# Where and when a natural-form copy of WK is loaded in an eight-core attention and FFN kernel

### What does this kernel compute?

```python
Q = x @ WQ.T + bQ                                   # x: (2, 4096, 2048) fp32
K = (x @ WK.T + bK).reshape(b, t, 4, 128)
V = (x @ WV.T + bV).reshape(b, t, 4, 128)
K = jnp.tile(K, (1, 1, 4, 1)).reshape(b, t, 2048)
V = jnp.tile(V, (1, 1, 4, 1)).reshape(b, t, 2048)
scores = einsum('btd,bsd->bts', Q, K)               # one softmax over all 2048 columns, causal
Z = (softmax(scores) / sqrt(128)) @ V
x = layernorm(x + Z @ proj)
g = (x @ gate_w.T) * gate_s                         # 5632 hidden columns
u = (x @ up_w.T) * up_s
x = layernorm(x + ((silu(g) * u) @ down_w.T) * down_s)
```

### What was edited?

`stg[5]` is no longer used. The first half of `wkn` (rows 0 and 1 of four) is loaded into its room as soon as the last key group of chunk 5 has been evacuated, in GpSimd's queue between the loads of chunks 6 and 7 of `x`. `stg[6]` is retired after the third value group of chunk 6 instead of after the fourth, and the fold that empties it for the last time issues the second half. The loads that stood before the last value groups of chunk 7 are gone. The order of the folds against the other work, and their number, stay the same.

```diff
         t_stg[b] = table[i] = P.ve(
             lambda e: e.tensor_add(dst, stg[b][:, 0, :], stg[b][:, 1, :]), [t1])
         stage(b)
+        if b == 6 and not use[6]:
+            load_wkn(1, t_stg[6])
...
+    t_wkn = [None, None]
+
+    def load_wkn(h, *waits):
+        t_wkn[h] = P.dma("gpsimd", lambda e: e.dma_start(
+            out=wkn[:, 2 * h:2 * h + 2, :], in_=wknd[:, 2 * h:2 * h + 2, :]), "wkn%d" % h, waits)
...
-    t_wkn = None
...
         if j == 5:
             retire(2)
-            use[5] = use[6] = True
-            stage(5, tk)
+            use[6] = True
             stage(6, tk)
...
         if j == 5:
             load_x(6, [t_kv[4], t_own[4], t_wq[14]])
+            load_wkn(0, tk)
             load_x(7, [t_kv[5], t_own[5]])
...
     v_group(6, 2, 1)
+    retire(6)
     turn_z(3)
     turn_ahead(2)
     folds(2)
     v_group(6, 3, 0)
-    retire(5, 6)
...
     v_group(7, 1, 0)
     turn_ahead(0)
     folds(1)
-    t_wkn = [P.dma("gpsimd", lambda e, h=h: e.dma_start(
-        out=wkn[:, 2 * h:2 * h + 2, :], in_=wknd[:, 2 * h:2 * h + 2, :]), "wkn%d" % h,
-        [t_stg[5], t_stg[6]]) for h in range(2)]
     v_group(7, 2, 1)
```

### What does the profiler show before the change?

One profiled execution on the slowest core, in us unless ns is written; L12 is line 12 of the kernel. 1 busy time (PEld: TensorE's weight loads), 2 busy tenths in 40 slices (PEclk: granted clock), 3 DMA queues, 4 the chain that ended last, 5 costly groups with the idle time before them and its releaser, 6 DMA issues.

```text
span 1314.1 us, 15247 instructions; the slowest of 8 cores (1308.0 to 1314.1 us)
## 1 busy us (share of the span) xinstructions
PE 1265.9 (96%) x6304; PEld 591.9 (45%) x6304; DVE 327.3 (25%) x527; ACT 174.8 (13%) x265; POOL 72.8 (6%) x138
## 2 busy tenths in 40 slices
PE   4999999969999999999999999999999999999997
PEld 1444445534444444444444444444444444444443
DVE  0034433634776111011101110111010031040435
ACT  0100002213555101110111011101110000000001
POOL 2110010000000000000100000000000000000000
PEclk9999999979999999999999999999999999999999
DMA  9999996661966455453984354443403446474544
GB/s 146 171 253 275 234 249 160 165 156 65 172 233 172 72 90 89 72 96 65 161 144 79 66 90 70 77 84 65 84 13 96 81 80 137 72 152 81 112 123 190
DMA packets 33460, 164.00 MB, mean 125 GB/s; under 512 B 3952, under 2 KB 4080, under 8 KB 20208
## 3 DMA queue, kind: packets, MB, share of 16 engines
q0 software_dynamic: 19296, 94.38, 43.4%
q1 hardware_dynamic: 13808, 67.30, 15.6%
q10 hardware_dynamic: 288, 1.34, 0.3%
HBM read 240.61 MB, written 16.78 MB: 196 GB/s over the span
## 4 chain that ended last, share of the span: by engine, by line
PE 93%; DMA 4%; DVE 1%; issue 1%; ACT 0%; POOL 0%; DVEq 0%; ACTq 0%; POOLq 0%; SPq 0%
PE pb L684 46%; PE pb L856 23%; PE pb L297 8%; PE pb L292 5%; PE pb L489 2%; PE pb L562 2%; PE pb L604 2%; DMA wk<-wkd 1%; DMA stg<-prd 1%; DMA xch<-xT 1%; PE pb L355 1%; PE pb L340 1%; PE pb L495 1%; PE pb L442 1%; PE pb L535 1%
## 5 line engine op out<-in xcount | busy, mean ns | idle before, releaser
L684 PE MATMUL pb<-x1T,gu 128*128 128x512 bf16 x2816 | 609.1, 379 | 0.0
L684 PEld LDWEIGHTS pb<-x1T,gu 128*128 128x128 bf16 x2816 | 275.3, 98 | 331.1
L856 PE MATMUL pb<-dT,hT 128*128 128x512 bf16 (+2 forms) x1436 | 304.3, 375 | 0.4 <-DVE hT L702 0.4
L856 PEld LDWEIGHTS pb<-dT,hT 128*128 128x128 bf16 x1436 | 140.1, 98 | 164.8 <-issue 0.9
L702 DVE SCALAR_TENSOR_TENSOR hT<-pb,usc,sil 128x512 bf16<-128x512 f32 x88 | 66.1, 751 | 515.8 <-PE pb L684 515.8
L696 ACT ACTIVATE sil<-pb,gsc 128x512 f32<-128x512 f32 x88 | 60.5, 687 | 513.0 <-PE pb L684 512.9
L297 PE MATMUL pb<-wv,xch 128*128 128x512 bf16 x512 | 112.6, 379 | 0.0
L292 PE MATMUL pb<-xch,wk 128*128 128x512 bf16 x384 | 87.1, 387 | 20.8 <-DMA xch<-xT 20.8
L297 PEld LDWEIGHTS pb<-wv,xch 128*128 128x128 bf16 x512 | 49.8, 98 | 59.0
L884 DVE SCALAR_TENSOR_TENSOR y<-pb,dsb 128x512 f32<-128x512 f32 x32 | 22.1, 691 | 216.3 <-PE pb L856 216.1
L292 PEld LDWEIGHTS pb<-xch,wk 128*128 128x128 bf16 x384 | 37.9, 100 | 68.8 <-issue 26.2
(11 more groups left out here) (87 smaller groups left out, 439.7 us busy)
## 6 DMA issues: line engine op xcount, KB each, us to landing
gu<-gud POOLq DMA_DIRECT2D x46, 1024.0 KB, 10.6
dT<-dnd POOLq DMA_DIRECT2D x44, 512.0 KB, 6.2
stg<-wqd SPq DMA_DIRECT2D x16, 1024.0 KB, 24.6
stg<-prd SPq DMA_DIRECT2D x16, 1024.0 KB, 7.9
xch<-xT POOLq DMA_DIRECT2D x31, 512.0 KB, 17.8
y<-xq SPq DMA_DIRECT2D x8, 1024.0 KB, 8.1
x1fd<-y SPq DMA_DIRECT2D x8, 1024.0 KB, 7.4
x1r<-x1fd SPq DMA_DIRECT2D x4, 2048.0 KB, 14.7
```

The lines of the kernel that those rows point to most:

```text
L684: tm = P.pe(lambda e, ct=ct: e.matmul(bank[bk][:], gu[s][:, w, ct, :], x1T[tch][:, ct, :], start=(ct == 0), stop=(ct == CT - 1)), [tg, bf[ ...
L856: return P.pe(lambda e: e.matmul(bank[tt if bk is None else bk][:, 0:hi - lo], hT[tt // 4][:, it, (tt % 4) * 128:(tt % 4 + 1) * 128], dT[s ...
```

### What were the times without the change?

| | |
|---|---|
| time, median of 3 | 1320.15 us (1319.49 to 1484.27) |
| the profiled execution's own time | 1315.66 us |
| its span, slowest core (all cores) | 1314.1 us (1308.0 to 1314.1) |
| granted TensorE clock, mean of a core | 0.990 to 0.994 of full speed |
| PE (matmul) busy | 1265.9 us, 96% |
| PEld (weight load) busy | 591.9 us, 45% |
| DVE busy | 327.3 us, 25% |
| ACT busy | 174.8 us, 13% |
| POOL busy | 72.8 us, 6% |
| chain that ended last | PE 93%, DMA 4%, DVE 1%, issue 1% |

### What was expected?

TensorE was taken to bound the kernel: 11.8 us of wait plus 2.4 us of clock make 14.2 us off, about 1 us given back, so 1320.15 - 13.2 = 1307 us, range 1303 to 1315 us.

### What happened to the run time?

Run time went down by 0.94%.

The changed kernel takes 1307.29 us (1305.31 to 1307.97), the kernel before beside it 1319.82 us: ratio 0.9906, 95% interval 0.9893 to 0.9919, or 12.5 us less. The forecast was 1307 us.

What follows compares the result with a forecast made beforehand.

Steps and rivals of the forecast that it cites:

- 265 and 268.8 us: Before `query_keys`: second half of `wkn` landed by 265 us, TensorE arriving at 268.8 us, so the whole wait should go.
- The wait: TensorE's wait before `query_keys`: claimed to be for the slower load of `wkn`, not the fold the row names; 11.8 us.
- Its size: Length of TensorE's wait before `query_keys`, 11.8 us, claimed to go entirely.
- The clock: The 64 matmuls after the wait: 9.31 us against 6.9 us at full clock, the pause costing another 2.4 us.
- About 1 us was to be given back: Loss set against the gain: folds or loads of `y` late against an earlier TensorE, about 1 us.
- a microsecond or two: VectorE's folds: with three folds instead of four for a piece to land, VectorE may be held that long.
- the prediction's count of folds: Last fold of `stg[6]`: counted as the one beginning at 243.62 us and ending near 246 us; second half issued after it.
- The other side that the forecast named: Proj pieces share queues with the second half, a fold delays chunk 7's value evacuations, TensorE stalls in several places; near 1324 us.

### Why was the prediction right?

The main cause of the measured 12.5 us: TensorE stood still before `query_keys` for 9.3 to 11.8 us on every core until the late loads of `wkn` had landed, and then ran 64 matmuls partly at half clock. The change issues both loads early enough (on core 7 the second half has landed by 267.5 us and TensorE would need it at 270.4 us; the forecast had 265 and 268.8 us), the wait falls to 0.8 us, and the 64 matmuls take 7.15 us in place of 9.31 us. With both loads put back in their old place and all else of the change kept, the wait was 14.4 to 18.4 us and the kernel took 1322.3 us, 6.0 us more than the kernel before beside it.

- The wait was laid to the load and not to the fold of VectorE that the row named, since the issue at 260.65 us and the longer landing of 19.3 us end at the start of the first matmul. Right: on six of eight cores the profile names the load itself, and the run with the loads late and the staging new has the wait.
- Its size was put at 11.8 us, all to go. It was 11.0 us. The other 0.8 us is a wait for PSUM bank 0, still being emptied by VectorE, that had been covered by the longer one. With `query_keys` starting in bank 1 this wait was gone, and the kernel took 1301.9 us beside 1303.5 us of the changed kernel; of these 1.6 us the trace explains 0.8 us.
- The clock was put at 2.4 us, from matmuls of 512 columns scaled to 256. It was 2.2 us on core 7, and 1.5 to 2.5 us over the cores. That the pause causes it is shown by the changed kernel with ten copies of ScalarE in a chain in front of TensorE: a pause of 11.3 us, the clock at 0.50 behind it while no transfer ran, 8.60 us for the 64 matmuls, and 1316.2 us, the time of the kernel before on the same chip (1316.3 us).
- About 1 us was to be given back by folds or loads of `y` that come late. The sum is right and its reason wrong, so that this term is luck: with three buffers VectorE waits 4.6 us in three folds on core 7 (2.97, 0.41 and 1.18 us) where a microsecond or two was forecast, and 0 to 3.6 us on the other cores, and none of it reaches TensorE, whose chain on core 7 has no wait from 258 to 270 us; what was given back is the wait for bank 0.
- "Retired after the third value group" does nothing by itself: the next two folds empty `stg[0]` and `stg[1]`, and `stg[6]` comes up only behind the old place. What makes its last fold early (it begins at 244.3 to 249.6 us, by core) is that with `stg[5]` gone the round is shorter, as the prediction's count of folds had it.
- The other side that the forecast named, VectorE stopping TensorE in several places for about 1324 us, did not come. It was near in another form: one buffer less, with loads that are not early, costs 6.0 us. Nor is one early half enough: with only the first half early the kernel took 1313.0 us, with only the second 1314.6 us, beside 1316.3 us before; on the slowest core a late half still landed 15.4 to 17.0 us after its issue.
- The spans of the slowest cores in the two profiles differ by only 7.7 us (1314.1 and 1306.4 us), since core 2 of the profile after came to `q_batch` at 195.9 us, where the others came at 190.6 to 192.6 us. It was already 2.7 us behind core 4 before chunk 5 of `x`; then both waited for it, 2.50 and 2.58 us, and the 52 matmuls behind the wait took 13.07 us on core 2 (granted clock 0.67 in its first 3 us) and 11.38 us on core 4 (clock 1.00). That lies ahead of everything that the change touches; from `q_batch` to the FFN core 2 took 176.0 us like the rest.

### What carries over to other kernels?

When an engine waits for several things at once, add issue time and landing time of each load and see which sum meets the end of the wait, whatever the row names. Giving up a buffer to start a load early pays when the load then clears the traffic that the lost buffer pushes later; move the whole load, and subtract from the gain the next wait that stands behind it. A long pause of TensorE costs more than its length: count the slow matmuls after it.

### What did the runs show of the hardware that was not expected?

- The cost of the clock does not grow with the pause. Over all cores the 64 matmuls took 8.4 to 10.0 us behind waits of 3.5 to 18.4 us, in no order of the waits, and 7.15 us with 0.8 us. The shortest and the longest of these waits, the first with the first half of `wkn` early (core 5), the second with both loads late (core 7):

```profile
PE pb L447 <- DMA wkn<-wknd: 3.5, 1, 3.5
270.18 9.79 PE pb L447 x64
...
PE pb L446 <- DMA wkn<-wknd: 18.4, 1, 18.4
287.09 8.88 PE pb L446 x64
```

- Near the short end the cost may also stay away: the waits of about 2.5 us for chunk 5 of `x` cost core 2 of the kernel after 1.7 us and core 4 nothing.
- The landing of the same loads depends on what else is under way: the slower of two halves issued together took 16.7 to 19.3 us in the kernel before and 21.8 to 25.8 us with two more 1 MB transfers and the start of a third beside them, in stretches where the DMA engines' share was 0.8 to 1.0.
